# Score masks of a local attention put into PSUM by one full-array product a bank, in place of four 32x32 products

## The diff under test

The mask of a bank becomes one product of the whole 128x128 identity with the whole table (128 partitions x 512 columns), where there were four products of 32x32 squares of the identity with 32 partitions of the table. For each tile that is two products instead of eight. The rows of the table now belong to their own window, so the special first window of a sequence is written into rows 0 to 31 alone, by one memset instead of two.

```diff
-TABLES = 2 + 2 * 2 * WT + 5
+TABLES = 2 + 2 * 2 * WT + 4
...
                     if half == 0:
 
-                        for win in range(WT):
-                            for r in range(2):
-                                at = DH * r + W * (win % 2)
-                                first = t % SEQT == 0 and win == 0
-                                nc.tensor.matmul(out[W * win:W * win + W, r, :], identb[at:at + W, at:at + W],
-                                                 bias[at:at + W, 1 if first else 0, :, :].rearrange("p h k -> p (h k)"),
-                                                 start=True, stop=False, skip_group_check=True)
+                        for r in range(2):
+                            nc.tensor.matmul(out[:, r, :], identb[:, :],
+                                             bias[:, 1 if t % SEQT == 0 else 0, :, :].rearrange("p h k -> p (h k)"),
+                                             start=True, stop=False, skip_group_check=True)
...
     pool.wait_ge(made, done)
-    for r in range(2):
-        nc.gpsimd.memset(bias[DH * r:DH * r + W, 1, :, 0:W], MASKED).then_inc(made, 1)
-        pool.wait_ge(made, done + r + 1)
+    nc.gpsimd.memset(bias[0:W, 1, :, 0:W], MASKED).then_inc(made, 1)
+    pool.wait_ge(made, done + 1)
     nc.gpsimd.tensor_copy(identb[:, :], ident[:, :]).then_inc(made, 1)
```

## The computation

```python
seq = jnp.arange(n).reshape(nw, w)                     # w = 32
seq_p = jnp.pad(seq, ((1, 0), (0, 0)), constant_values=-1)
jt = jnp.concatenate([seq_p[:nw], seq_p[1:]], axis=1)
it = seq[:, :, None]
jb = jt[:, None, :]
mask = (it < jb) | (it > jb + w) | (jb == -1)
sim = jnp.einsum('bhwie,bhwje->bhwij', bq, bk2) * QK_SCALE
sim = jnp.where(mask, -jnp.finfo(sim.dtype).max, sim)
attn = jax.nn.softmax(sim, -1)
out = jnp.einsum('bhwij,bhwje->bhwie', attn, bv2)
```

## Where the time went without the edit

| | |
|---|---|
| measured time, median of 2 runs | 2176.63 us (2175.33 to 2177.93) |
| profiled execution, its own time | 2173.7 us |
| its span | 2171.9 us |
| mean granted TensorE clock | 0.975 |
| TensorE matmuls busy | 2047.5 us (94%), 35763 records |
| TensorE weight loads busy | 1363.5 us (63%) |
| GpSimd busy | 1519.4 us (70%) |
| VectorE busy | 1498.0 us (69%) |
| ScalarE busy | 1286.9 us (59%) |
| 16 DMA engines, queue 1 | 31.1% |

### Its profile

The page is one execution under the profiler, slowest core; times in us unless marked ns, Lnnn a source line. Parts: engine busy times, 40 slices in busy tenths (PEclk is TensorE's granted clock), DMA queues, the critical chain, the costliest instruction groups (busy, mean ns, idle before and its releaser), DMA issues. The chain is left out here.

```text
span 2171.9 us, 84233 instructions
## 1 busy us (share of the span) xinstructions
PE 2047.5 (94%) x35763; PEld 1363.5 (63%) x35763; DVE 1498.0 (69%) x2265; ACT 1286.9 (59%) x1844; POOL 1519.4 (70%) x2307
## 2 busy tenths in 40 slices
PE   5988888887999999999999999999999999999996
PEld 2455555554666676666766667666676666766664
DVE  3344444447878777777777787778877788777872
ACT  2566677733566655666556565666656666566652
POOL 3244444447878788787877887778877788777870
PEclk7699999998999999999999999999999999999998
DMA  2899999951324222242222422224222242222221
GB/s 86 262 333 333 344 350 344 340 201 49 73 63 117 61 70 65 63 115 61 70 63 62 115 64 65 63 65 118 63 66 63 63 118 64 65 63 63 68 65 40
DMA packets 119956, 261.51 MB, mean 120 GB/s; under 512 B 29044, under 2 KB 34080, under 8 KB 118816
## 3 DMA queue, kind: packets, MB, share of 16 engines
q1 hardware_dynamic: 102176, 189.01, 31.1%
q10 hardware_dynamic: 17408, 67.11, 9.6%
HBM read 87.06 MB, written 68.29 MB: 72 GB/s over the span
## 5 line engine op out<-in xcount | busy, mean ns | idle before, releaser
L638 DVE TENSOR_TENSOR turned<-ring,ropes 128x1024 f32<-128x1024 f32 x384 | 452.2, 1220 | 305.3 <-PE ring L458 305.3
L235 POOL TENSOR_TENSOR roped<-turned 128x512 f32<-128x512 f32 x384 | 520.5, 1382 | 174.3 <-PE ring L468 172.1
L458 PE MATMUL ring<-wqkv,xT 128*128 128x512 f32 x1152 | 569.8, 618 | 4.7 <-ACT xT L323 3.5
L270 POOL TENSOR_TENSOR roped<-roped,rnorm 128x1024 f32<-128x1024 f32 x192 | 361.3, 1903 | 7.5
L1126 POOL TENSOR_SCALAR less<-less,lowest 128x512 f32<-128x512 f32 x256 | 175.2, 697 | 261.6 <-DVE lowest L1097 261.6
L1097 DVE CUSTOM_DVE_ANT_0 less<-ps_b,shifted 128x512 f32<-128x512 f32 x256 | 166.7, 689 | 217.4 <-DMA shifted<-scratch_w 90.3
L458 PEld LDWEIGHTS ring<-wqkv,xT 128*128 128x128 f32 x1152 | 199.5, 193 | 162.5 <-issue 151.2
L364 ACT COPY pT<-ring 128x1024 f32<-128x1024 f32 x96 | 97.2, 1012 | 304.4 <-PE ring L505 304.4
L312 ACT ACTIVATE squares<-ring 128x1024 f32<-128x1024 f32 x192 | 197.3, 1027 | 56.6 <-DVE turned L638 56.6
L524 PEld LDWEIGHTS ring<-pT,vwin 64*64 64x64 f32 x12288 | 198.5, 134 | 50.7 <-issue 50.2
L524 PE MATMUL ring<-pT,vwin 64*64 64x32 f32 x12288 | 219.8, 220 | 3.6 <-issue 2.1
(11 more groups left out here) (135 smaller groups left out, 3291.2 us busy)
## 6 DMA issues: line engine op xcount, KB each, us to landing
vwin<-v SPq DMA_DIRECT2D x1536, 64.0 KB, 2.0
shifted<-scratch_w ACTq DMA_DIRECT2D x64, 1024.0 KB, 11.6
scratch_w<-wrows SPq DMA_DIRECT2D x48, 1026.0 KB, 10.7
scratch_w<-x SPq DMA_DIRECT2D x16, 1026.0 KB, 10.2
wqkv<-in_l_wqkv SPq DMA_DIRECT2D x6, 1536.0 KB, 6.7
wo<-in_l_wo SPq DMA_DIRECT2D x6, 512.0 KB
w<-in_l_w SPq DMA_DIRECT2D x6, 342.0 KB
w<-in_l_w SPq DMA_DIRECT2D x6, 171.0 KB
```

The costliest lines, as they stand in the source:

```text
L235: nc.gpsimd.tensor_tensor(halves[2][:, :, side, :], halves[0][:, :, side, :], halves[1][:, :, 1 - side, :], ALU.add).then_inc(s[name + "_a ...
L270: nc.gpsimd.tensor_tensor(whole, whole, norm, ALU.mult).then_inc(s[name + "_roped"], 1)
L458: last = nc.tensor.matmul(out[:, half, :], xT[:, t % SEQT * P:(t % SEQT + 1) * P], wqkv[:, layer_of(t), at + half * 512:at + (half + 1) * ...
L638: ins = nc.vector.tensor_tensor(turned[:, n, part, :].rearrange("p (h d) -> p h d", d=DH), heads, table, ALU.mult)
```

## Forecast, written ahead of the run

TensorE was taken to bound the layers, busy 1588.24 of 1605.00 us. The mask block's 0.43 against 0.34 us, 0.09 us more times 96, gave 8.4 us, so 2184.5 us was predicted, range 2177 to 2193.

## Measured

Slower: a run takes 0.77% more time than it did.

The kernel with the change takes 2191.64 us (median of 30 runs) where the kernel before takes 2176.51 us (median of 29 in the same comparison): a ratio of 1.0077, with a 95% interval of 1.0059 to 1.0095. That is 12.8 to 20.7 us more, 16.8 in the middle (the two medians are 15.1 us apart). The forecast was 8 us more. Its direction was right and its time of 2184.5 us too low: half of the increase was not in the sum.

What follows compares the result with a forecast made beforehand.

Steps and rivals of the forecast that it cites:

- the sum: Mask block in the layers: 0.43 against 0.34 us, 0.09 us more a tile, times 96 = 8.4 us.
- The mechanism and the mask term: Mask products between V projection and scores: eight squares stream side by side, two full-array products cannot; 0.09 us more a tile.
- the 0.11 us of loads: Mask block before the change: weight loads that nothing hides, 0.11 us of the 0.34 us until the scores start.
- the 0.21 us stream: Mask block: one bf16 stream of 512 columns, taken as half of a 0.43 us float32 record.
- hidden score loads: Rival: full-width mask hides the first score loads, 0.1 us less a tile; masks 0.05 us cheaper, 2172 us; no separate chance.
- The full-array weight loads are hidden: Mask block after the change: its weight loads hide behind streams; if unhidden, 0.1 us more a tile, 2194 us.
- It goes almost whole into the time: In the layers, what the mask products hold TensorE's queue for, 96 times, goes almost whole into the time.
- Twelve fewer instructions in a place where TensorE waits for none of them bring nothing: Mask block on TensorE: removing six products and their loads a tile gains no time through fewer instructions.

## Looking back

### Why the prediction had the direction right and half of the size

**The mechanism and the mask term: right.** The forecast said that eight 32x32 products share one stream of 512 columns while two full-array products need two, 0.43 us against 0.34 us, so 0.09 us a tile and 8.4 us in all, of which its time of 2184.5 us takes 8. Measured from the start of the V projection to the start of the scores it is 2.25 us before and 2.35 us after, 0.10 us; a projection followed by scores alone takes 1.91 us to them, so the block adds 0.34 and 0.43 us. Two smaller sums do not come out: the 0.11 us of loads and the 0.21 us stream that should make 0.34 us add to 0.32, and hidden score loads (0.1 us less a tile) would leave the masks 0.01 us cheaper than before, not 0.05. With every mask product issued twice the squares cost 0.22 us a tile more and the full-array ones 0.43 us. The Trainium skill, "TensorE: Matmul & The Clock Gate", section "Part 3: Packing small matmuls — row/col tiling", says that products at different 32x32 positions of the array run concurrently, and the eight squares in 0.41 us agree.

**The full-array weight loads are hidden: right.** In one tile they start at 1203.37 and 1203.80 us, under the last matmul of the projection, which streams until about 1203.70, and under the first mask product. The scores' loads behind a full-array product are not hidden: their start comes 0.19 us later behind a projection than the start of transposes does (1.91 against 1.72 us).

**It goes almost whole into the time: right for this term.** The median time of four tiles went from 67.55 to 67.88 us, which is 7.9 us in 24 rounds (7.0 us if no interval is left out). It is not only the block: the start of the V projection to the start of the Q projection grew by 0.08 us on average, as the first scores got 0.02 us shorter, and in the tile that has the feed-forward's hidden products TensorE waits another 0.1 us or so for VectorE's gate, which it hardly did before (3.0 us in 16 waits against 0.3 us in 2). The forecast had neither, and they nearly cancel.

**"Twelve fewer instructions in a place where TensorE waits for none of them bring nothing": wrong, and this is the step that failed.** Their number sets where the packets of TensorE's code begin and end. The code comes by transfers of 16 KB, 256 instructions, on the same 16 DMA engines that load the next layer's weights once a layer. In the kernel after, TensorE passed one border 15.4 us after the mask group at the load, then went through the 256 instructions of dense attention products in about 3.1 us. The packet that it needed next started 17.8 to 18.9 us after that mask group, and 16.3 to 16.9 us after it when the weight load was cut to one partition. With 10688 instructions a layer this border met these products in one layer of five. In the other four the packet was as late, 2.5 to 4.0 us behind the border before it, but TensorE took 5.0 to 6.6 us from border to border there, 0.3 to 0.7 us of it waiting. With 10496, exactly 41 packets, the border meets them in all five. TensorE stood still for 2.18, 2.25, 2.25, 2.82 and 1.75 us there, where the kernel before had one wait of 1.76 us. In two of the five layers the granted clock then fell, as it did behind the one long wait of before. The windows around them, with TensorE's clock in the third column from the end:

```profile
1237.00:1242.00 5.00, 4.47 (x60) 2.02 (x63) 0.23 (x1) 2.11 (x4) 4.67 (x7) 0.66 0.23 56
```

```profile
965.00:969.00 4.00, 3.78 (x15) 1.20 (x21) 0.00 (x0) 2.24 (x4) 3.58 (x8) 0.59 0.29 70
1515.00:1519.00 4.00, 3.78 (x13) 1.24 (x19) 0.00 (x0) 2.02 (x4) 3.42 (x9) 0.57 0.34 82
```

The first is of the kernel before, the others of the kernel after: full speed is 2.4 GHz, and most of each window ran at the lower level, 1.2 GHz. Part of the stall comes back: GpSimd builds the next layer's rotation tables in these tiles (two operations of 1.26 us), and the next tile takes 18.6 us before where there was no long wait and 17.3 to 17.6 us after; I read this as GpSimd catching up while TensorE stands. Net, the two tiles behind each load, five times, went from 196.96 to 204.77 us; five ordinary pairs went up by 1.15 us, so the stall is worth 6.7 us.

**The main cause, then.** Of the 12.9 us that the layers took longer in the profile, about 7.9 us are the ordinary tiles, whose source is the second stream of the mask block, and about 6.7 us are TensorE waiting for its own code beside the weight loads; the other tiles give back 1.7 us. Of these, 1.6 us are the last interval: there the kernel before waited 1.19 us for its code, the granted clock fell (0.76 from 2111 to 2118 us), and the feed-forward's hidden products took 6.88 us where they take 5.31 us after. Four tests show the second part. With the weight loads of four layers cut to one partition on both sides, the change cost 8.9 us in time (plus or minus 4.5) and not 16.8. With the code of the changed kernel moved by half a packet, by 128 added instructions ahead of the layers, the five waits were gone and the layers took 6.7 us less; its whole time cannot show this, as the added instructions cost up to 11 us. With the old masks and the same borders as after, five waits of 2.3 to 3.1 us appeared. With the full-array products issued twice, which moves the borders again, one of the five waits was left. The whole time bears out the sum no closer than its intervals: 12.8 to 20.7 us measured, 14.6 us from the trace's two parts before the 1.7 us that come back.

The Trainium skill, "Runtime: NRT & Kernel Launch", section "Instruction fetch mechanics", says that code is refilled in blocks of 16 KiB, 256 instructions, by the sequencer's own DMA queue, and calls the cost of crossing a block "mostly hidden". The packets of 16384 bytes agree, and in the changed kernel's ordinary tiles the waits for code come to under 1.5 us in all; behind a weight load it was not hidden, 1.75 to 2.82 us a layer.

### What to carry to other kernels

Products that cover one corner of the array each can share a stream; before six of eight are merged away, count the streams of columns, not the products. In a long unrolled program TensorE's instruction count is a variable of its own: look at "issue" waits beside large loads, and if an edit makes them appear, compare the two kernels with the code moved by part of a packet before its cost is put down to the edit. Compare kernels over the stage that the edit touches: here the spans differed by 8.1 us and the layers by 12.9 us, because the first stage, which the change hardly touches, ended anywhere from 503.6 to 538.5 us in eight profiles, two of them with added instructions.

### What the runs showed of the hardware that I had not expected

- A large load delayed the start of an instruction packet by 1.4 to 2.4 us: it started 2.5 to 3.5 us after TensorE had passed the border before it, and 0.9 to 1.5 us after it with the load cut. The packet itself took 1.1 to 1.2 us, and TensorE went on 1.3 to 1.5 us after its end. The 256 instructions between the two borders went by in about 3.1 us in the attention products, less than all that together.
- Where TensorE waited over 0.3 us for its code, in 39 places of eight kernels, it stood 194 to 196 instructions over a multiple of 256.
- Waits on a count long reached are not free on TensorE: 64 added instructions, each with two such waits, held it for 5.14 us, 80 ns each, and 128 of them for 10.97 us more than the place had without them, 86 ns each.
- Behind waits of 2.25 and 2.82 us (965 and 1515 us, after) and 1.76 us (1237 us, before) the granted clock fell to 1.2 GHz, and behind others of 2.18, 2.25 and 1.75 us (691, 1240 and 1790 us, after) it did not. So one packet border moved the time by two amounts.
